# VectorE gates each block's sums from PSUM, GpSimd takes a ninth product per chunk, and the chunk loop is written out

## What was changed

The copy by ScalarE and the gate by GpSimd go; VectorE multiplies `py` by silu(z) straight into `yg`, in the second unit of the next block, between the first scan of that unit and its product with C. TensorE's next block now waits for this gate. The units whose first product GpSimd does become nine per chunk, at other places, and some of its other steps move by one or two units. The loop over chunks 2 to 5 becomes plain Python, so that all eight chunks are written out. In the setup, three of the copies of folded weights go behind the first embedding. In the experts the gather gets row places of its own (`gidx`), so that writing them no longer waits for a scatter; the scatter's places are written just ahead of the rows; the owners of the tiles are found before the tiles' index matrices; the weights of tiles 1 to 3 are all asked for ahead of the later down weights, without waiting for the gathers.

```diff
-POOL_C = (0, 4, 13, 15, 16, 17, 19, 23)
+POOL_C = (0, 4, 8, 10, 13, 15, 16, 18, 23)
...
                 if w in POOL_C and i == 0:
                     v.tensor_tensor_scan(x_in, h_in, x_in, 0.0, ALU.mult, ALU.add).then_inc(hc_ok, 1)
+                    gate_behind(v, c, w)
                     continue
                 v.tensor_tensor_scan(h_in, h_in, x_in, 0.0, ALU.mult, ALU.add).then_inc(scan_ok, 1)
+                if i == 0:
+                    gate_behind(v, c, w)
                 v.wait_ge(scan_ok, scans(c, w, i))
                 v.tensor_tensor(x, h, half_of(crep[:, ng], i), ALU.mult).then_inc(hc_ok, 1)
...
             if ng == 0:
-                wait(pe, y_sb, NC * e + o)
+                wait(pe, gated, NC * e + o)
...
-        def act_y(act, c, d, o):
-
-            wait(act, qfull, QJ * (c - 1) + 2)
-            act.wait_ge(filled, 32)
-            act.wait_ge(y_ok, U2 * c + UD * d + NG * (o + 1))
+        def dve_gate(v, c, d, o):
+            e = 2 * c + d
+            v.wait_ge(zs_ok, e + 1)
+            wait(v, qfull, QJ * (c - 1) + 2)
+            v.wait_ge(filled, 32)
+            v.wait_ge(y_ok, U2 * c + UD * d + NG * (o + 1))
             for lo, hi in ((0, LI), (LI, L)):
                 yv = py[:, 0:T].rearrange("p (b l) -> p b l", b=CB)[:, :, lo:hi]
-                op = act.activation(yg[:, d, o, CB * lo:CB * hi].rearrange("p (b l) -> p b l", b=CB), yv, ACT.Copy)
-            op.then_inc(y_sb, 1)
-
-        def pool_gate(gp, c, d, o):
-
-            e = 2 * c + d
-            gp.wait_ge(zs_ok, e + 1)
-            gp.wait_ge(y_sb, NC * e + o + 1)
-            for lo, hi in ((0, LI), (LI, L)):
                 zv = zs[:, d, o, :].rearrange("p (b l) -> p b l", b=CB)[:, :, lo:hi]
-                yv = yg[:, d, o, CB * lo:CB * hi].rearrange("p (b l) -> p b l", b=CB)
-                op = gp.tensor_tensor(yv, yv, zv, ALU.mult)
+                op = v.tensor_tensor(yg[:, d, o, CB * lo:CB * hi].rearrange("p (b l) -> p b l", b=CB), yv, zv, ALU.mult)
             op.then_inc(gated, 1)
 
+        def gate_behind(v, c, w):
+            if w % NG != 1:
+                return
+            g = w // NG - 1
+            if g >= 0:
+                dve_gate(v, c, g // NC, g % NC)
+            elif not at_start(c):
+                dve_gate(v, c - 1, 1, NC - 1)
...
+        FIRST = 5
+
         def act_rest(act):
             act.wait_ge(w_in, LOADED)
             act.activation(aneg[:], aneg[:], ACT.Exp).then_inc(set_act, 1)
-            act_fold_in(act, range(len(GROUPS)))
+            act_fold_in(act, range(FIRST))
+
+        def act_folds_left(act):
+            act_fold_in(act, range(FIRST, len(GROUPS)))
...
-        FETCH = {10: ["load"], 14: ["pstat"], 18: ["angle"], 20: ["bias"], 23: ["turn"]}
+        FETCH = {10: ["load"], 14: ["pstat"], 18: ["angle"], 22: ["bias"], 23: ["turn"]}
...
-        BACK = {2: ["out01"], 3: ["out01_add"], 4: ["out2"], 5: ["out2_add"], 6: ["rs"], 7: ["shift"], 8: ["h2_norm"], 11: ["h2"],
+        BACK = {2: ["out01"], 3: ["out01_add"], 4: ["out2"], 5: ["out2_add"], 6: ["rs"], 8: ["shift"], 9: ["h2_norm"], 11: ["h2"],
...
-            for step in ("embed", "embed_rs", "x1", "negate", "xT", "xT_out"):
+            for step in ("embed", "embed_rs", "x1", "folds_left", "negate", "xT", "xT_out"):
...
-            with eng.Fori(2, NCH - 2) as c:
+            for c in range(2, NCH - 2):
                 run(eng, steps, plan(c, False, False, True))
...
-            gp.indirect_dma_start(xs[:, b, :], None, dram["x3"], bass.IndirectOffsetOnAxis(ap=yidx[:, r:r + 1], axis=0)).then_inc(xs_in[b], 16)
+            gp.indirect_dma_start(xs[:, b, :], None, dram["x3"], bass.IndirectOffsetOnAxis(ap=gidx[:, r:r + 1], axis=0)).then_inc(xs_in[b], 16)
...
-        def dve_y(v, j, b, n):
+        def dve_y(v, j, b, n, r):
+            v.tensor_copy(yidx[:, r:r + 1], place[:, bass.ds(j, 1)]).then_inc(yx_ok, 1)
+            wait(v, y_out[b], 16 * n)
             v.wait_ge(y_ps, j + 1)
-            wait(v, y_out[b], 16 * n)
             v.wait_ge(wt_ok, j + 1)
             v.tensor_scalar(ys[:, b, :], yps[:, 0:D], yweight[:, b:b + 1], None, ALU.mult).then_inc(y_sb, 1)
 
-        def dve_idx(v, j, b, n, r):
-
-            wait(v, y_out[b], 16 * (n - 1))
-            v.tensor_copy(yidx[:, r:r + 1], place[:, bass.ds(j, 1)]).then_inc(ix_ok, 1)
+        def dve_idx(v, j, r):
+            v.tensor_copy(gidx[:, r:r + 1], place[:, bass.ds(j, 1)]).then_inc(ix_ok, 1)
...
             sp.dma_start(dram["x3"][0:NTOK, XR:XW].rearrange("(p t) e -> p t e", t=NTT), row_w[:]).then_inc(weights_out, 16)
+            sp.wait_ge(rv.sem, rv.after("owner", 0))
+            for j in range(1, NW):
+                sp_tile(sp, j, j)
             for e in range(3, HEAD):
                 down_weights(e)
-            sp.wait_ge(rv.sem, rv.after("owner", 0))
-            sp_tile(sp, 1, 1)
             for b in range(2):
                 sp.wait_ge(xs_in[b], 16)
-            for j in range(2, NW):
-                sp_tile(sp, j, j)
```

More of the change, by code:

```diff
@@ L204, in build_mamba @@
         y_ok = sem("states_summed")
-        y_sb = sem("y_evacuated")
         gated = sem("y_gated")
@@ L1157, in build_mamba @@
         KEEP = {5: ["keep"], 8: ["keep_x1"], 12: ["kept"]}
-        TAKEN = NG
-        GATES = [[TAKEN + 2] * NC, [TAKEN + 2, TAKEN + 2, TAKEN + 1]]
         SPREAD = {"B": -6, "C": -3}
@@ L1180, in plan @@
                             spread[w + U2].append(("spread", c + 1, (d, ng, which)))
[L1181 to L1189, removed]
             put(DIR, 0, c, 1)
@@ L1222, in plan @@
                     yield "sum", c - 1, U2 - 1
-                yield from taken[w]
                 yield from slots[w]
@@ L1327, in _ @@
                 "ahead": pool_input,
-                "gate": lambda e, c, k: pool_gate(e, c, *k),
                 "bias": lambda e, c, k: pool_bias(e, c),
@@ L1339, in _ @@
                 "rest": lambda e, c, k: act_rest(e),
+                "folds_left": lambda e, c, k: act_folds_left(e),
                 "fold_out": lambda e, c, k: act_w2t(e),
@@ L1356, in _ @@
                 "decay": act_decay,
-                "y_out": lambda e, c, k: act_y(e, c, *k),
                 "angle": lambda e, c, k: act_angle(e, c),
@@ L1491, in build_experts @@
         ys = sb("ys", [128, 2, D])
+        gidx = sb("gidx", [128, 4], I32)
         yidx = sb("yidx", [128, 4], I32)
@@ L1519, in build_experts @@
         y_sb = sem("rows_ready")
-        ix_ok = sem("row_places_ready")
+        ix_ok = sem("gather_places_ready")
+        yx_ok = sem("scatter_places_ready")
         own_ok = sem("own_weights_picked")
@@ L1627, in pool_y @@
             alone(gp)
+            gp.wait_ge(yx_ok, j + 1)
+            if not isinstance(j, int):
+                alone(gp)
             wait(gp, y_out[1 - b], 16 * (n + b))
@@ L1639, in build_experts @@
         rv = Steps(sem("routing_dve"), "max0 eq0 cand0 best0 pick0 left max1 eq1 cand1 best1 pick1 both diff "
-                   "den w0 w1 totals cum tiles0 tiles1 tiles2 ends starts excl off map s slots slot in_tile at_row in_tile_f at_row_f "
-                   "tile0 id0 row0 tile1 id1 row1 ge sum owner empty above token place began of_tile")
+                   "den w0 w1 totals cum tiles0 tiles1 tiles2 ends ge sum owner starts excl off map s slots slot in_tile at_row in_tile_f at_row_f "
+                   "tile0 id0 row0 tile1 id1 row1 empty above token place began of_tile")
         MIDDLE = float(NTOK // 2)
@@ L1700, in dve_route @@
             turn(v, v.tensor_tensor_scan(ends[:], one8[:], tiles_f[:], 0.0, ALU.mult, ALU.add), "ends")
+            turn(v, v.tensor_tensor(le[:], tile_f[:].unsqueeze(2).to_broadcast([128, NJ, E]), ends[:].unsqueeze(1).to_broadcast([128, NJ, E]), ALU.is_ge), "ge")
+            turn(v, v.tensor_reduce(owner_f[:], le[0:1], AX.X, ALU.add), "sum")
+            turn(v, v.tensor_scalar(owner[:], owner_f[:], float(E - 1), None, ALU.min), "owner")
             turn(v, v.tensor_tensor(starts[:], ends[:], tiles_f[:], ALU.subtract), "starts")
@@ L1717, in dve_route @@
                 turn(v, v.tensor_tensor(is_row[:, k], col[:].unsqueeze(1).to_broadcast([128, NTT, 128]), at_row_f[:, k].unsqueeze(2).to_broadcast([128, NTT, 128]), ALU.is_equal), f"row{k}")
-            turn(v, v.tensor_tensor(le[:], tile_f[:].unsqueeze(2).to_broadcast([128, NJ, E]), ends[:].unsqueeze(1).to_broadcast([128, NJ, E]), ALU.is_ge), "ge")
-            turn(v, v.tensor_reduce(owner_f[:], le[0:1], AX.X, ALU.add), "sum")
-            turn(v, v.tensor_scalar(owner[:], owner_f[:], float(E - 1), None, ALU.min), "owner")
             v.wait_ge(rt_t, 1)
@@ L1727, in dve_route @@
             turn(v, v.scalar_tensor_tensor(place[:, 0:NJ], token[:], MIDDLE, empty[:], ALU.add, ALU.add), "place")
-            dve_idx(v, 0, 0, 0, 0)
-            dve_idx(v, 1, 1, 0, 1)
+            dve_idx(v, 0, 0)
+            dve_idx(v, 1, 1)
```

(13 more changed lines are left out.)

## What the kernel has to compute

```python
def _mamba(x, ...):                      # once forward, once on the flipped sequence
    xc, z = jnp.split(x @ in_w.T, 2, axis=-1)
    u = jax.nn.silu(xconv)               # xconv: causal convolution of xc over 4 steps
    dtx, Bm, Cm = jnp.split(u @ xproj_w.T, [dt_rank, dt_rank + n], axis=-1)
    dt = jax.nn.softplus(dtx @ dt_w.T + dt_b)
    dA = jnp.exp(dt[..., None] * A)
    dBu = dt[..., None] * Bm[:, :, None, :] * u[..., None]
    def step(h, inp):
        dA_t, dBu_t, C_t = inp
        h = dA_t * h + dBu_t
        return h, jnp.einsum('bdn,bn->bd', h, C_t)
    y = ys.transpose(1, 0, 2) + u * Dp
    y = y * jax.nn.silu(z)               # the gate
    return y @ out_w.T

top_logits, top_idx = jax.lax.top_k(logits, 2)
top_w = jax.nn.softmax(top_logits, axis=-1)
for e in range(8):
    w_e = jnp.sum(top_w * (top_idx == e), axis=-1)
    out = out + (silu(xf @ Wg[e].T) * (xf @ Wu[e].T)) @ Wd[e].T * w_e[:, None]
```

## Baseline

| | us |
|---|---|
| median of 3 runs (lowest to highest) | 1696.59 (1695.55 to 1696.84) |
| profiled execution, its own time | 1691.85 |
| its span | 1690.1 |
| VectorE busy | 1291.1 (76%) |
| TensorE busy | 1437.7 (85%) |
| GpSimd busy | 1126.6 (67%) |
| ScalarE busy | 883.5 (52%) |

### Profiler output for the unedited kernel

The page is one execution under the profiler, slowest core; times in us unless marked ns, Lnnn a source line. Parts: engine busy times, 40 slices in busy tenths (PEclk is TensorE's granted clock), DMA queues, the critical chain, the costliest instruction groups (busy, mean ns, idle before and its releaser), DMA issues. The chain is left out here.

```text
span 1690.1 us, 23615 instructions
## 1 busy us (share of the span) xinstructions
PE 1437.7 (85%) x6746; PEld 960.1 (57%) x6747; DVE 1291.1 (76%) x1446; ACT 883.5 (52%) x1985; POOL 1126.6 (67%) x656
## 2 busy tenths in 40 slices
PE   6877897989789788968978897898772999999997
PEld 4444454546445444534544454454342899999996
DVE  4499999999999999999999999999966222222222
ACT  3565766766676676677666667766620111111111
POOL 2486887988787798879778887977931333433333
PEclk9897998989899898989989898998885999999999
DMA  3414223131422314041223404133105766777772
GB/s 97 169 39 140 76 79 129 63 149 38 149 76 90 110 71 161 13 172 64 97 75 111 153 18 157 48 113 123 45 17 185 247 201 203 220 213 206 216 213 56
DMA packets 68578, 202.91 MB, mean 120 GB/s; under 512 B 17846, under 2 KB 31436, under 8 KB 68492
## 3 DMA queue, kind: packets, MB, share of 16 engines
q1 hardware_dynamic: 54426, 184.89, 31.3%
q0 software_dynamic: 13488, 16.13, 5.3%
q10 hardware_dynamic: 578, 0.99, 0.2%
HBM read 189.95 MB, written 12.03 MB: 120 GB/s over the span
## 5 line engine op out<-in xcount | busy, mean ns | idle before, releaser
L728 POOL TENSOR_TENSOR ring<-dtu,brep 128x1536 f32<-128x1536 f32 x191 | 662.2, 3472 | 153.8 <-DVE states L750 99.8
L770 PE MATMUL py<-ring,ident 128*128 128x384 f32 x1536 | 593.5, 535 | 132.8 <-ACT yg L783 83.6
L750 DVE TENSOR_TENSOR_SCAN states<-states,ring 128x768 f32<-128x768 f32 x320 | 560.5, 1751 | 4.7 <-POOL ring L728 3.2
L770 PEld LDWEIGHTS py<-ring,ident 128*128 128x128 f32 x1536 | 307.8, 207 | 383.3 <-issue 103.5
L713 ACT ACTIVATE states<-dt_,aneg 128x376 f32<-128x376 f32 x768 | 406.6, 561 | 0.1
L752 DVE TENSOR_TENSOR ring<-states,crep 128x768 f32<-128x768 f32 x320 | 306.3, 957 | 11.0
L710 ACT ACTIVATE states<-zero_cols 128x16 f32<-128x16 f32 x384 | 70.3, 183 | 324.2 <-DVE ring L752 300.5
L1593 ACT ACTIVATE act_g<-gate 128x768 f32<-128x768 f32 x55 | 44.6, 811 | 306.4 <-PE up L1587 306.4
L1550 POOL DMA_INDIRECT xs<-x_scratch,yidx x56 | 55.4, 990 | 221.3 <-DVE yweight L1622 192.0
L1616 DVE COPY yidx<-place 128x1 int32 (+1 forms) x56 | 8.5, 154 | 250.8 <-DMA out_tokens<-ys,yidx 250.7
L530 PE MATMUL pf<-xT,wxz 97*128 97x384 f32 (+1 forms) x384 | 145.8, 518 | 20.3 <-ACT zs L545 19.4
(11 more groups left out here) (250 smaller groups left out, 1897.1 us busy)
## 6 DMA issues: line engine op xcount, KB each, us to landing
brep<-b_c_rows SPq DMA_DIRECT2D x64, 768.0 KB, 4.1
crep<-b_c_rows SPq DMA_DIRECT2D x64, 768.0 KB, 5.8
w<-in_w SPq DMA_DIRECT2D x55, 768.0 KB, 4.4
rest<-in_w_rest SPq DMA_DIRECT2D x55, 384.0 KB, 4.9
wd<-in_wd SPq DMA_DIRECT2D x8, 576.0 KB, 6.4
ptok<-in_p_tok SPq DMA_DIRECT2D x8, 384.0 KB, 6.8
pT<-in_p_T SPq DMA_DIRECT2D x7, 384.0 KB, 7.4
out_tokens<-h SPq DMA_DIRECT2D x8, 288.0 KB, 2.2
```

Of the source, the lines that this page charges most:

```text
L728: gp.tensor_tensor(ring[:, w % NRING], dtu[:, d, o, :].unsqueeze(1).to_broadcast([128, GN, T]), brep[:, ng], ALU.mult).then_inc(dbu_ok, 1)
L750: v.tensor_tensor_scan(h_in, h_in, x_in, 0.0, ALU.mult, ALU.add).then_inc(scan_ok, 1)
L770: mm = pe.matmul(py[:, 0:T], ident[:], ring[:, w % NRING, i, :], start=(ng == 0 and i == 0), stop=False)
```

## On the chip

The kernel now needs 1.5% less time.

| | before | after |
|---|---|---|
| median of the runs beside each other (lowest to highest) | 1696.07 us (1693.92 to 1696.84, 4 runs) | 1670.22 us (1669.99 to 1670.52, 4 runs) |
| ratio, 95% interval | | 0.985 [0.983, 0.987] |
| profiled execution, its own time | 1691.85 us | 1670.36 us |
| its span | 1690.1 us | 1668.6 us |
| up to the first scan | 66.3 us | 62.8 us |

The kernel is 26 us faster. The profiled executions stand 21.5 us apart, since that of before was one of its shorter ones: 3.5 us of that lie ahead of the scans, 8.4 in the scan stage and 9.5 behind it. (The stages are cut where the trace starts VectorE's first scan and ends its last.)

The account below looks back on a forecast made before the run. VectorE was taken to set the pace between about 127 and 1270 us. The scan stage growing by about 7 us and the expert part's about -12 summed to -5 us: 1692 us, range 1675 to 1711.

Parts of the forecast that it names:

- the expert part: Expert stage: gather no longer waits for an earlier tile's scatter, owners found earlier, three folds moved; about -12 us.
- the scan stage then grows by about 7 us: Scan stage: 33.3 us of gates on VectorE, less 4 hidden, 8 of products and 14 of idle time.
- The way to the slower side: VectorE takes over the output matmul wait, 17.9 us in seven waits; kernel then about 1710 us; chance of slower 0.35.
- The gates' own time: Scan stage, VectorE: 47 more gates at 0.709 us, 33.3 us, with about 0.1 us each hidden behind a scan, -4.
- The eight products with C: Scan stage: a ninth product per chunk for GpSimd takes eight products of 957 ns and their waits off VectorE, -8 us.
- Idle time was to fall by 14 us: Direct scans: the written-out loop and a ScalarE without copies give back VectorE idle time, -14 us together.
- The loop's 7.3 us: Direct scans: 7.3 us of issue idle time where the loop turns in three places, removed by writing the loop out.
- the waits for ScalarE's decays: Direct scans: 7.4 us of VectorE idle time, most of it to come back once ScalarE has no copies.
- the slower tiles ahead of them: Expert stage: tiles ahead of the 40 tiles, estimated to gain as much again as those tiles' 5 us.
- the owners and the folds: Owners of the tiles found earlier and three folds moved back: perhaps 2 us gained.

## Looking back

### Why the prediction was wrong

**The direction was right and the size was not.** The forecast was 5 us faster, 1692 us, and 1675 us at the least; the kernel took 1670.22 us where it had taken 1696.07, a ratio of 0.985 [0.983, 0.987]. The forecast owed its direction to the expert part alone: the scan stage was forecast to grow by about 7 us, and it shrank by 8.4.

**The main cause of the measured outcome** has two halves. The expert part, put alone behind the old scan stage, made the kernel 11.7 us faster (0.993 [0.991, 0.995]); the forecast had about 12, with the moved folds in it. In the scan stage the change added 42.8 us to VectorE, 24.7 of gates and 18.1 of waiting ahead of them, and the stage still became 8.4 us shorter, because VectorE lost 31.1 us of hidden waiting for GpSimd (46.2 to 15.1 us), 11.5 us of products and 7.8 us of other idle time. The 31.1 us are the term that the forecast did not have.

**The step that failed: "the scan stage then grows by about 7 us".** The sum counted VectorE's work and the idle time that the profile books for it, and put at nothing a wait that lies inside busy time. Where a VectorE instruction reads two tiles from SBUF while a GpSimd product runs, it is shown as started and ends only after that product; what it takes above its time alone is called its stretch here. In the trace of before this holds for 24 instructions of the scan stage, all of them beside a GpSimd product: the one of 1152 columns, 1.35 us by itself, took up to 4.48 us and ended 1.21 or 1.22 us behind the product in all seven cases; those of 768 columns (0.96 us) ended 0.81 or 0.82 us behind it in all eight, those of 192 (0.42 us) 0.21 or 0.22 in all nine. With the three instructions of 1152 columns made to read one tile, the old kernel became 20 us faster (0.988 [0.986, 0.990]): the stretch fell from 46.2 to 27.2 us and the scan stage by 17.9, and two of them that ran wholly inside a product of 3.47 us kept their 1.34 us. An instruction of the stretched kind with one of its two tiles in PSUM (192 columns) kept its 0.40 to 0.41 us in all seven chunks beside GpSimd. So the second tile in SBUF is what waits. The Trainium skill says so: in "SBUF — State Buffer", section "Who interferes with whom", a VectorE instruction with two SBUF inputs contends with a GpSimd instruction that reads SBUF, since its second input comes through a read interface that both share. The trace agrees, by the 24 instructions above. The scans, the products with C and the new gate have one operand in PSUM, and no such stretch shows in them: the scans' sum is 643.7 us before and 643.5 after, and after the change no product with C took more than 0.96 us and no piece of 256 columns of a gate more than 0.42, nearly all of them beside GpSimd's work.

The warning stood in the trace of before, in VectorE's groups by shape: two lines of 1152 columns each, with means of 2593 and 1358 ns in the scan stage. Here a mean well above that of an equal shape, with no idle time booked, was a wait.

**Why the waiting went: the gates left GpSimd.** In a unit of the old kernel a gate of 1.15 us stood just in front of a product for the ring, and the product ran on into the time of VectorE's smaller instructions. With the gate alone moved to VectorE, the stretch fell from 46.2 to 16.8 us with GpSimd's order as it was; with the new order alone it only fell to 40.2. And with the whole change but the old order it stayed at 13.5. So it is the moving of the gates, and not the order, that keeps the two engines apart. It makes GpSimd earlier and VectorE later at once; in the one unit where the two were told apart, an instruction of 4.46 us became 1.54 us shorter, 1.12 of that by GpSimd's product starting earlier and 0.38 by VectorE's own gate.

**The gate by itself does not pay.** Moved alone it made the kernel 6.5 us slower (1.004 [1.003, 1.005]): 47 us of gates and waits for 29 us of stretch, 3 of products and 6 of other idle time. It pays with the order: in the whole change, going back to eight products and the old places costs 13 us by the medians and 16 by the ratios (0.995 against 0.985 of the kernel before); in the profiled executions the products with C grew by 8.6 us and idle time by 8.5. A GpSimd without gates has room for the ninth product. The new order without the gate was worth 8.7 us.

**The way to the slower side came true and did not decide.** The forecast named as its strongest danger that VectorE would take over the wait for the output matmuls, 17.9 us in seven waits. It did: all of the 18.1 us of idle time ahead of gates is at the first gate of a chunk, 2.3 us in six chunks and 4.2 in the last, and each of these gates starts 0.09 us after the end of an output matmul. (14.0 us of it are booked as issue; that these too are the wait for the output matmul is read from the 0.09 us.) It was paid by the 31.1 us.

**The other terms.** The gates' own time was forecast as 33.3 less 4 hidden, 29 us, and is 24.7 us, 0.53 us a gate: behind a scan more of it is hidden. The eight products with C that GpSimd takes over were put at 8 us and are 11.5; part of that may be the gates hiding the products' start, since the new order alone gave 7.7. Idle time was to fall by 14 us. The loop's 7.3 us went, but the waits for ScalarE's decays grew from 8.6 to 16.0 us in the two groups of scans, although ScalarE lost its copies: that part of the step was wrong, and why they grew stays open. The loop alone made the kernel 3.7 us faster (0.998 [0.997, 0.999]); in its profiled execution the scan stage was 6.4 us shorter, and the uneven tiles of the old expert part gave some of it back. The experts' 12 us were 5 for 40 tiles, as much again by estimate for the slower tiles ahead of them, and 2 for the owners and the folds. In the profiled execution of the whole change the first ten steps from tile to tile give 5.5 us and the next 42 give 6.7, 12.2 in all, and 2.7 are lost to the routing, the first tile and the end, so that no gain shows from the owners found earlier. That the gather's own places are what steadies the tiles is argued from the chain, in which the scatter's transfer stood before and no longer stands; it was not tried apart from the new order of the weights. The folds moved behind the embedding were not tried alone; the first scan starts at 62.8 and 62.9 us in the two kernels that have them moved, and at 65.9 to 68.9 in the six that do not.

**The sum of the parts.** Gate, order, experts and loop, each alone, give +0.4, -0.6, -0.7 and -0.2%, together -1.1%; the whole gives -1.5%. The missing 0.4% are 7 us: 3 to 6 of them are the earlier first scan, if the folds are its cause, and the rest is within the intervals, or lies in the gate and the order helping each other; the runs don't tell which.

### What to carry to other kernels

Before adding work to the engine that bounds a stage, compare the means of its groups with other groups of the same columns: time that is booked as busy can be a wait for another engine, and moving work can win it back. VectorE's instructions that read two SBUF tiles should stand where GpSimd is idle, or read one operand from PSUM; here, behind a GpSimd gate of 1.15 us, a VectorE instruction of 0.42 us took 1.87 us, although GpSimd was not the bottleneck. A small copy that shares a buffer between two uses, like one set of row places for a gather and a scatter, can tie two queues together: the expert part in which it was split gave 0.7%.

### What the runs showed of the hardware

A VectorE instruction of 0.42 us took 1.87 us, and one of 1.35 us took 4.46 us, beside a GpSimd product of 3.45 us, with no idle time in the profile; with one input it kept 1.34 us beside a product of 3.47 us. Each of the three turns of the chunk loop cost VectorE 2.4 us of issue, and none was left where the chunks were written out. In the Trainium skill, "Runtime: NRT & Kernel Launch", section "Instruction fetch mechanics", a taken branch whose target has to be fetched stalls the engine; the 2.4 us agree with that, and no run here shows that the fetch is what took them.
